# One aggregate of a four-network graph kernel moved to fp32 on the raw adjacency, and the last aggregate cut into a half and two quarters

## Chip, cores, metric

One core of a Trainium2 chip runs the kernel. The metric is the device time of one execution in microseconds. Over three runs the kernel before took 744.79 us in the median (743.3 to 747.1).

## What is computed

Eight graphs of 1024 nodes with 64 features each (`x`, 8 x 1024 x 64, and a dense 1024 x 1024 adjacency for each) go through four networks. After each one stands `x = layernorm(x + network(x))`. All is fp32, and cut to what matters here the reference is:

```python
# network 1
messages = adj @ x
dh = tanh(concat([x, messages]) @ W1 + b1) @ W2 + b2
# network 2
out = adj @ (x @ weight) + bias
# network 3 (network 4 is the same with other weights)
h = x @ W_embed
for i in range(3):
    h = relu(adj @ (h @ Wl[i] + bl[i]))
return (h @ W_proj + b_proj) * node_mask
```

So each graph needs eight products with its adjacency, one in network 1, one in network 2, and three in each of networks 3 and 4.

## The kernel before

The work of a graph is cut into eight steps `k` = 0 to 7, one for each product with the adjacency: k = 0 is network 1, k = 1 network 2, k = 2 to 4 network 3, k = 5 to 7 network 4. Two graphs are worked on together, in slots s = 0 and 1, and the text writes (k, s) for step k of slot s. There are four such pairs, u = 0 to 3, here called the first to the fourth pair. Nodes lie in eight chunks of 128 (`CH`), `HC` = 4 of them to a half. "Aggregate" is the product with the adjacency, "dense" one of the small products with weights.

**Two ways to multiply by the adjacency.** The raw adjacency of a graph arrives in one buffer `raw`, shared by both slots, in four slots of two chunks each (`load_raw`). Step 0 multiplies it directly: `aggregate_x` (L826) takes a chunk of `x_in` (128 x 64) as the stationary operand and sends 512 columns of `raw` past it, in plain fp32. The stationary has only 64 columns, so the two halves of the result go to two halves of the array's columns, rows 0 to 63 and 64 to 127 of one PSUM bank. Steps 1 to 7 take a split adjacency instead: ScalarE rounds `raw` to `a_hi` (L418) and VectorE writes the rest, `a_lo` (L572), both fp32r, which the array takes in one instruction instead of two. Their stationary operand is likewise a rounded part and a rest, side by side in `stat` or `xstat`: ScalarE's `round_xn` (L474) and VectorE's `split_stat` (L578). `aggregate` (L843, its matmul on L866) issues two matmuls for each chunk and half in the narrow steps (k = 1, 2, 5), three in the others. In step 1 rows 0 to 63 of the result hold the product of the rounded part, rows 64 to 127 that of the rest, and the weights stand twice in `w_whole`, one under the other, so that the dense product (`node_layer`, L759, its matmul on L764) adds them up.

**The order on TensorE** is written out by hand. `stage(k, s, ...)` (L874) issues the aggregate of (k, s) and puts the dense products of the step before it, which is of the other slot, at two places within it, which `DENSE_AT` gives as counts of matmuls. So while one slot aggregates, ScalarE copies the other slot's result out of PSUM (`take_aggregate`, L444), its dense product runs between two matmuls, and VectorE, ScalarE and GpSimd make the layer norm and the next stationary operand. The aggregate of (1, 1) took all its `a_hi` products ahead of its `a_lo` products, as VectorE finishes `a_lo` of the second graph late.

**The layer norm** behind steps 0, 1, 4 and 7 (VectorE's `norm`, L670) adds the residual (L637), ScalarE squares (L463), VectorE sums (L643), the root is taken on GpSimd (L353, L357) or on ScalarE (L468) with a reciprocal on VectorE (L664), VectorE scales (L667), and the next stationary operand is rounded and split. GpSimd's `residual` (L360, L377) adds the bias of the next step to `xn` in place, once `stat_ready` says that nobody needs `xn` without it.

**VectorE's order in a pair** (`pair`, L719): norm of (0, 1), then the splits of the second graph's adjacency for slots 1 to 3 (from the second pair on slot 1 ahead of the norm), then `finish` for (1, 0), (1, 1), (2, 0) and so on. **SyncE's queue** (L315) asks for the next pair's `raw` slots one after the other, each once its slot has been read and split, then for `x_in`, `node_in` and the masks, and stores each result.

**The end.** The last aggregate, (7, 1) of the fourth pair, has 48 matmuls of 512 columns, the first half's 24 and then the second half's. Behind it stand the second half's copy, dense product and norm, and the store of 256 KB.

Of the kernel before, what the change touches and what calls it, by code (L numbers as in the profile page):

```python
# [53 lines left out]
DENSE_AT |= {(0, 0): (4, 6), (0, 1): (5, 12), (7, 1): (6, 6), (1, 0): (5, 16), (1, 1): (5, 16)}  # L54
# [9 lines left out]
NARROW_K = (0, 1, 2, 5)  # L64
SUMMED_K = (2, 5)
ORDER = [(k, s) for k in range(8) for s in range(2)]

FILLS = [(k, s) for k in (2, 5) for s in range(2)]

def graph_networks(nc: bass.Bass, x, x_feat, adj_t, mask, weights, whole, biases, out):  # L70
    with ExitStack() as ctx:
# [112 lines left out]
        def n_stat(k, h, u):  # L184
            return u * 14 + (2 * (k - 1) + h + 1)
# [40 lines left out]

        def per_node(a, h=None):
# [12 lines left out]
        def stat_lo(s, k, h):  # L240
# [3 lines left out]
            return stat[s][:, h * HC:(h + 1) * HC, w:2 * w]  # L244

# [15 lines left out]
        def _(sp):  # L261
            def load_raw(s, u, slots=range(SLOTS)):
                b = batch(s, u)
                empty = s == 0 and begins(u)
                for j in slots:
                    if not empty:

                        if j < SLOTS - 1:
                            sp.wait_ge(raw_read[j], b)
                        else:  # L270
                            sp.wait_ge(agg_done[1 - s], n_agg(0, 1, u if s == 1 else u - 1))
                        sp.wait_ge(a_lo_ready[j], b)
                    sp.dma_start(raw[:, 2 * j:2 * j + 2, :], adj_t[b, :, 2 * j:2 * j + 2, :]).then_inc(raw_loaded[j], 16)

            def load_x(s, u):
                if not begins(u):

                    sp.wait_ge(x_centered[s], u)
                    sp.wait_ge(agg_done[s], n_agg(0, 1, u - 1))
                sp.dma_start(x_in[s][:], x[batch(s, u)]).then_inc(x_loaded[s], 16)  # L280
# [10 lines left out]
            def load_mask(s, u):  # L291
# [3 lines left out]
                sp.dma_start(mk[s][:], mask[batch(s, u)]).then_inc(mask_loaded[s], 16)  # L295

# [18 lines left out]
            def pair(u, more):  # L315
# [11 lines left out]
                store(1, u)  # L327
                if more:
                    load_mask(1, u + 1)
# [3 lines left out]
            sp.wait_ge(out_stored, 16 * B)  # L333

        @block.gpsimd
        def _(pool):
# [23 lines left out]
            def residual(s, u, k):  # L360
# [45 lines left out]
        def _(act):  # L406
# [37 lines left out]
            def take_aggregate(k, s, u, halves=range(2)):  # L444

                for h in halves:
                    act.wait_ge(agg_done[s], n_agg(k, h, u))
                    nc.scalar.activation(work[s][:, cols(h)], agg[s][:, cols(h)],  # L448
                                         ACT.Copy if k == 1 else ACT.Relu).then_inc(work_ready[s], 1)

# [25 lines left out]
            def norm(k, s, u):  # L476
# [8 lines left out]
                if k < 7:  # L485
# [33 lines left out]
            def pair(u, more):  # L519
# [37 lines left out]
                else:  # L557
                    for s in range(2):
                        finish(7, s, u)
                        norm(7, s, u)  # L560
# [5 lines left out]
        def _(dve):  # L566
# [8 lines left out]
            def split_stat(s, u, k, source, h):  # L575

                dve.wait_ge(stat_hi_ready[s], n_stat(k, h, u))
# [50 lines left out]
            def add_residual(k, s, u):  # L628

                dve.wait_ge(xb_ready[s], n_residual(k, u))  # L630
                for h in range(2):
# [3 lines left out]
                    else:  # L635
                        dve.wait_ge(node_done[s], n_node(k, 1 if k == 0 else h, u))
                        nc.vector.tensor_tensor(y(s, h), network_out(k, s, h), half_of(xn[s], h), ALU.add).then_inc(y_done[s], 1)  # L637
# [32 lines left out]
            def norm(k, s, u):  # L670
# [3 lines left out]
                if k < 7:  # L674
                    for h in range(2):
                        split_stat(s, u, k + 1, features_of(xn[s], k + 1, h), h)

# [41 lines left out]
            def pair(u, more):  # L719
                if not begins(u):  # L720
                    split_adj(1, u, range(1, 2))
                norm(0, 1, u)
                split_adj(1, u, range(1 if begins(u) else 2, SLOTS))
                for k, s in ORDER[2:-2]:
# [12 lines left out]
                else:  # L737
                    for s in range(2):
                        norm(7, s, u)
# [5 lines left out]
        def _(pe):  # L745
# [45 lines left out]
            def first_dense(k, s, u):  # L791
# [7 lines left out]
                for h in range(2):  # L799
# [7 lines left out]
                    else:  # L807
# [34 lines left out]

            def aggregate(k, s, u, start, stop):  # L843

                if k == 0:
                    aggregate_x(s, u, start, stop)
                    return
# [5 lines left out]
                if (k, s) == (1, 1):  # L853
                    steps = [(c, i, h) for i in range(len(terms)) for c in range(CH) for h in range(2)]
                else:
                    steps = [(c, i, h) for h in range(2) for c in range(CH) for i in range(len(terms))]
# [102 lines left out]
```

## Time and profile before

| | |
|---|---|
| median of three runs | 744.79 us |
| lowest, highest | 743.3, 747.1 us |
| the profiled execution's own time | 746.61 us |
| its span, from the first to the last instruction | 744.8 us |
| TensorE matmul busy | 727.4 us, 98% of the span, 3684 instructions |
| VectorE, ScalarE, GpSimd busy | 42%, 37%, 14% |
| mean granted TensorE clock, as a share of 2.4 GHz | 0.993 |
| DMA | 41.63 MB, 15.1% of the queues' time |

The profile shows one execution. A program's fp32 matmul appears as two instructions, an fp32r one as one. A matmul's time reaches from its start to its modelled end, and since matmuls are pipelined the next one starts earlier; what one costs is the distance from start to start. Times in the views count from the first instruction.

### The profile page before, as it was taken

To read this page: it belongs to the slowest core of one execution; us is meant where nothing else is said; L and a number is where in the kernel's file an instruction comes from. 1 tells how busy PE (TensorE), PEld (TensorE's weight loads), DVE (VectorE), ACT (ScalarE), POOL (GpSimd) and SP (SyncE) were. 2 spreads that over 40 slices of the span, in tenths; PEclk is the share of its full clock that TensorE was granted. 3 is DMA by queue.
4 is the path that set the end of the run, shared out by engine and by line. 5 is a ranking of instruction groups with operands and counts; after the bars stand their busy time and mean duration, and the time that the engine had idled before them with its cause. 6 is when DMAs were issued, how large, how long until landed. Compare 5 with 4: busy or idle time off the path is not lost.

```text
span 744.8 us, 8880 instructions
## 1 busy us (share of the span) xinstructions
PE 727.4 (98%) x3684; PEld 573.0 (77%) x3684; DVE 313.7 (42%) x532; ACT 279.1 (37%) x460; POOL 107.4 (14%) x113
## 2 busy tenths in 40 slices
PE   6989999999999999999999999999999999999996
PEld 1468888887658888888666888888856788888885
DVE  5674313423667322431657532232275742124213
ACT  5633312524355421441545432243255443125212
POOL 0351001000325100100035400100023520010000
PEclk9999999999999999999999999999999999999999
DMA  9750000000725000000243400000033000000000
GB/s 351 277 213 0 1 1 0 1 1 1 254 72 212 1 1 0 1 1 0 82 174 128 155 1 1 1 0 1 1 134 121 16 1 1 1 0 1 1 0 29
DMA packets 10105, 41.63 MB, mean 56 GB/s; under 512 B 2385, under 2 KB 2513, under 8 KB 5969
## 3 DMA queue, kind: packets, MB, share of 16 engines
q1 hardware_dynamic: 10064, 41.06, 15.1%
q8 instruction: 29, 0.48, 0.3%
q14 instruction: 12, 0.09, 0.0%
HBM read 38.96 MB, written 2.10 MB: 55 GB/s over the span
## 4 chain that ended last, share of the span: by engine, by line
PE 91%; DVE 3%; DMA 3%; POOL 1%; ACT 1%; issue 0%; SPq 0%; DVEq 0%
PE agg L866 68%; PE den L764 10%; PE agg L836 6%; PE agg L764 4%; DMA raw<-adj_t 3%; PE den L752 2%; DVE a_lo L572 1%; POOL ln_d L357 1%; PE agg L787 1%; PE den L777 1%; DVE ln_q L643 1%; ACT work L463 0%; DVE work L637 0%; DVE xn L667 0%; ACT a_hi L418 0%
## 5 line engine op out<-in xcount | busy, mean ns | idle before, releaser
L866 PE MATMUL agg<-a_hi,stat 128*128 128x512 f32 x1152 | 362.0, 394 | 0.5
L866 PEld LDWEIGHTS agg<-a_hi,stat 128*128 128x128 f32 x1152 | 212.8, 188 | 52.6 <-issue 8.1
L866 PE MATMUL agg<-a_lo,stat 128*128 128x512 f32 x640 | 240.4, 391 | 0.4 <-DVE a_lo L572 0.4
L866 PEld LDWEIGHTS agg<-a_lo,stat 128*128 128x128 f32 x640 | 120.0, 188 | 29.0 <-issue 3.2
L448 ACT ACTIVATE work<-agg 128x512 f32<-128x512 f32 x80 | 46.9, 597 | 182.4 <-PE agg L866 182.4
L866 PE MATMUL agg<-a_hi,xstat 128*128 128x512 f32 x256 | 101.5, 396 | 2.1 <-DVE xstat L578 2.1
L866 PE MATMUL agg<-a_lo,xstat 128*128 128x512 f32 x256 | 101.9, 398 | 0.0
L572 DVE TENSOR_TENSOR a_lo<-raw,a_hi 128x2048 fp32r<-128x2048 f32 x32 | 79.7, 2511 | 24.5 <-ACT a_hi L418 24.3
L764 PEld LDWEIGHTS den<-w_whole,work 128*128 128x128 f32 x640 | 78.9, 195 | 7.7 <-issue 4.9
L595 DVE TENSOR_TENSOR work<-den,bias 128x512 f32<-128x512 f32 x32 | 22.2, 692 | 142.1 <-PE den L764 142.1
L764 PE MATMUL den<-w_whole,work 128*128 128x64 f32 (+1 forms) x640 | 78.8, 277 | 0.0
L506 ACT ACTIVATE stat<-work 128x512 fp32r<-128x512 f32 x64 | 40.5, 632 | 87.8 <-DVE work L595 87.8
L836 PE MATMUL agg<-raw,x_in 128*64 128x512 f32 x256 | 61.2, 621 | 7.9 <-DMA raw<-adj_t 7.9
L418 ACT ACTIVATE a_hi<-raw 128x2048 fp32r<-128x2048 f32 x32 | 60.6, 1903 | 8.7 <-DMA raw<-adj_t 6.3
L377 POOL TENSOR_TENSOR xn<-xn,spare 128x512 f32<-128x512 f32 x16 | 20.6, 1287 | 299.7 <-DVE xstat L578 299.7
L463 ACT ACTIVATE work<-work 128x256 f32<-128x256 f32 x64 | 24.4, 418 | 99.1 <-DVE work L634 50.8
L866 PEld LDWEIGHTS agg<-a_hi,xstat 128*128 128x128 f32 x256 | 48.7, 190 | 12.9 <-DVE xstat L578 3.3
L866 PEld LDWEIGHTS agg<-a_lo,xstat 128*128 128x128 f32 x256 | 48.7, 190 | 9.7
L608 DVE TENSOR_TENSOR work<-den,mk 128x256 f32<-128x256 f32 x32 | 13.3, 423 | 97.8 <-PE den L764 97.8
L836 PEld LDWEIGHTS agg<-raw,x_in 128*64 128x64 f32 x256 | 17.8, 141 | 41.6 <-issue 37.9
L595 DVE TENSOR_TENSOR work<-agg,bias 128x512 f32<-128x512 f32 x32 | 22.2, 692 | 65.1 <-PE agg L764 65.1
L578 DVE TENSOR_TENSOR stat<-work,stat 128x512 fp32r<-128x512 f32 x64 | 44.0, 687 | 3.3
(61 smaller groups left out, 470.5 us busy)
## 6 DMA issues: line engine op xcount, KB each, us to landing
raw<-adj_t SPq DMA_DIRECT2D x32, 1024.0 KB, 5.0
x_in<-x SPq DMA_DIRECT2D x8, 256.0 KB, 5.5
node_in<-x_feat SPq DMA_DIRECT2D x16, 128.0 KB, 5.9
out<-spare SPq DMA_DIRECT2D x8, 256.0 KB, 2.0
w_whole<-whole SPq DMA_DIRECT2D x1, 352.0 KB, 9.3
bias<-biases SPq DMA_DIRECT2D x1, 352.0 KB, 9.6
work<-weights SPq DMA_DIRECT2D x1, 320.0 KB, 10.9
mk<-mask SPq DMA_DIRECT2D x8, 4.0 KB, 6.2
```

The costliest lines, as they stand in the source:

```text
L377: nc.gpsimd.tensor_tensor(xn[s][:], xn[s][:], term, ALU.add).then_inc(xb_ready[s], 1)
L418: nc.scalar.activation(a_hi[s][:, 2 * j:2 * j + 2], raw[:, 2 * j:2 * j + 2], ACT.Copy).then_inc(a_hi_ready[j], 1)
L448: nc.scalar.activation(work[s][:, cols(h)], agg[s][:, cols(h)], ACT.Copy if k == 1 else ACT.Relu).then_inc(work_ready[s], 1)
L463: nc.scalar.activation(sq(s, h), y(s, h), ACT.Square, scale=D ** -0.5).then_inc(ln_squared[s], 1)
L506: nc.scalar.activation(stat_hi(s, k + 1, h), node_form(work[s], h), ACT.Copy).then_inc(stat_hi_ready[s], 1)
L572: nc.vector.tensor_tensor(a_lo[s][:, 2 * j:2 * j + 2], raw[:, 2 * j:2 * j + 2], a_hi[s][:, 2 * j:2 * j + 2].bitcast(F32), ALU.subtract).th ...
L578: nc.vector.tensor_tensor(stat_lo(s, k, h), source, stat_hi(s, k, h).bitcast(F32), ALU.subtract).then_inc(stat_ready[s], 1)
L595: nc.vector.tensor_tensor(node_form(work[s], h), node_form(source, h), b_all, ALU.add).then_inc(msg_biased[s], 1)
L752: ins = nc.tensor.matmul(target[:, cols(h)], wt, src[:, cols(h)], start=(start and i == 0), stop=(stop and i == len(terms) - 1))
L764: ins = nc.tensor.matmul(target[:, out_at:out_at + width], work[s][:, c * P:(c + 1) * P], w_whole[:, at:at + width], start=True, stop=True)
L836: ins = nc.tensor.matmul(agg[s][rows(h), 0:HALF], x_in[s][:, c, :], raw[:, c, cols(h)], start=(c == 0), stop=(c == CH - 1))
L866: ins = nc.tensor.matmul(agg[s][:, cols(h)], stationary[:, c, at], src[s][:, c, cols(h)], start=(c == 0 and i == 0), stop=(c == CH - 1 and ...
```

## The change

**1. The aggregate of (1, 1) goes to the raw adjacency.** `ON_RAW` names the steps that use it; (1, 1) is new there. `aggregate_xn` is `aggregate_x` with `xn` of slot 1 in place of `x_in`: 16 fp32 matmuls in two column tiles instead of 32 fp32r ones. No stationary operand is made for it, so (0, 1) loses two ScalarE and two VectorE instructions, and TensorE waits for `ln_scaled` of (0, 1) instead of `stat_ready`. ScalarE's copy out of PSUM is one instruction instead of two, and the dense product is a `paired_layer` in which two tiles of 64 rows run side by side. As `xn` must now stay as it is until the aggregate is through, GpSimd writes `xn` plus bias to `x_in` of slot 1. The raw buffer must stay too: SyncE waits for `agg_done` of (1, 1) before it loads the next pair's first graph, and for the residual of (1, 1) before it loads `x_in` of slot 1.

**2. VectorE's order.** The splits of the second graph's adjacency now stand one each behind the norms of (0, 1), (1, 0) and (1, 1); the first to need them is (2, 1), which waits for `a_lo_ready`. The dense products of (1, 0) and (1, 1) stand behind 3 and 4 matmuls instead of 5 and 5.

**3. The last aggregate** comes in three parts (`PARTS`): four chunks of columns, two and two. Each has its matmuls, its copy out of PSUM, its dense product, its norm and its store. The quarters have matmuls of 256 columns, 24 each. Mask and residual are one VectorE instruction for each chunk of 64 columns.

```diff
-DENSE_AT |= {(0, 0): (4, 6), (0, 1): (5, 12), (7, 1): (6, 6), (1, 0): (5, 16), (1, 1): (5, 16)}
+DENSE_AT |= {(0, 0): (4, 6), (0, 1): (5, 12), (7, 1): (6, 6), (1, 0): (3, 3), (1, 1): (4, 4)}
+ON_RAW = ((0, 0), (0, 1), (1, 1))
+PARTS = [(0, HC), (HC, HC + 2), (HC + 2, CH)]
...
 def load_raw(s, u, slots=range(SLOTS)):
+                        if s == 0:
+                            sp.wait_ge(agg_done[1], n_agg(1, 1, u - 1))
...
 def residual(s, u, k):
-                pool.wait_ge(stat_ready[s], n_stat(k + 1, 1, u))
+                if (k + 1, s) in ON_RAW:
+                    pool.wait_ge(ln_scaled[s], n_node(k, 1, u))
+                else:
+                    pool.wait_ge(stat_ready[s], n_stat(k + 1, s, 1, u))
-                nc.gpsimd.tensor_tensor(xn[s][:], xn[s][:], term, ALU.add).then_inc(xb_ready[s], 1)
+                nc.gpsimd.tensor_tensor(biased(s, k + 1)[:], xn[s][:], term, ALU.add).then_inc(xb_ready[s], 1)
...
 def pair(u, more):   # VectorE
-                if not begins(u):
-                    split_adj(1, u, range(1, 2))
                 norm(0, 1, u)
-                split_adj(1, u, range(1 if begins(u) else 2, SLOTS))
-                for k, s in ORDER[2:-2]:
+                split_adj(1, u, range(1, 2))
+                norm(1, 0, u)
+                split_adj(1, u, range(2, 3))
+                norm(1, 1, u)
+                split_adj(1, u, range(3, SLOTS))
+                for k, s in ORDER[4:-2]:
                     finish(k, s, u)
...
+            def aggregate_xn(s, u, start, stop):
+                for n in list(range(CH * 2))[start:stop]:
+                    c, h = divmod(n, 2)
+                    if c % HC == 0 and h == 0:
+                        pe.wait_ge(ln_scaled[s], n_node(0, c // HC, u))
+                    ins = nc.tensor.matmul(agg[s][rows(h), 0:HALF], xn[s][:, c, :], raw[:, c, cols(h)],
+                                           start=(c == 0), stop=(c == CH - 1))
...
+                if k == 1 and (k, s) in ON_RAW:
+                    pe.wait_ge(work_ready[s], n_work(k, 1, u))
+                    for half in paired_layer(den[s], s, NODE_W[k]):
+                        half.then_inc(node_done[s], 1)
...
-                    if k == 1 and c % 2 == 0 and h == 0:
-                        pe.wait_ge((a_hi_ready if i == 0 else a_lo_ready)[c // 2], batch(s, u) + 1)
+                    if k == 1 + s and c % 2 == 0 and i == 0 and h == 0:
+                        pe.wait_ge(a_lo_ready[c // 2], batch(s, u) + 1)
...
 # TensorE, end of the last pair
-                    stage(7, 1, u, 7, 0, u)
-                    first_dense(7, 1, u)
+                    last_aggregate(u, 0, 0, 6)
+                    first_dense(7, 0, u)
+                    last_aggregate(u, 0, 6, None)
+                    last_aggregate(u, 1, 0, 10)
+                    last_dense(u, 0)
+                    last_aggregate(u, 1, 10, None)
+                    last_aggregate(u, 2, 0, 8)
+                    last_dense(u, 1)
+                    last_aggregate(u, 2, 8, None)
+                    last_dense(u, 2)
```

On TensorE, in the first pair, this stood from the first matmul of (1, 1) on (`agg<-a_hi,stat` is its aggregate, `den<-w_whole,work` the dense product of (1, 0)):

```order
L866 MATMUL agg<-a_hi,stat 128x512 [waits a_hi_ready0,stat_ready1]
L866 MATMUL agg<-a_hi,stat 128x512 x3
L866 MATMUL agg<-a_hi,stat 128x512 [waits a_hi_ready1]
L764 MATMUL den<-w_whole,work 128x64 [waits work_ready0,w_centered]
L764 MATMUL den<-w_whole,work 128x64 x3
L764 MATMUL den<-w_whole,work 128x64 [waits work_ready0]
L764 MATMUL den<-w_whole,work 128x64 x3
L866 MATMUL agg<-a_hi,stat 128x512 x3
```

Now it is the following, up to the first dense matmul of (1, 1); `agg<-raw,xn` is the new aggregate, `agg<-a_hi,xstat` that of (2, 0):

```order
L936 MATMUL agg<-raw,xn 64x512 [waits ln_scaled1]
L936 MATMUL agg<-raw,xn 64x512 x2
L847 MATMUL den<-w_whole,work 128x64 [waits work_ready0,w_centered]
L847 MATMUL den<-w_whole,work 128x64 x3
L847 MATMUL den<-w_whole,work 128x64 [waits work_ready0]
L847 MATMUL den<-w_whole,work 128x64 x3
L936 MATMUL agg<-raw,xn 64x512 x5
L936 MATMUL agg<-raw,xn 64x512 [waits ln_scaled1]
L936 MATMUL agg<-raw,xn 64x512 x7
L964 MATMUL agg<-a_hi,xstat 128x512 [waits stat_ready0]
L964 MATMUL agg<-a_lo,xstat 128x512
L964 MATMUL agg<-a_hi,xstat 128x512
L964 MATMUL agg<-a_lo,xstat 128x512
L870 MATMUL den<-w_whole,work 128x64 [waits work_ready1,w_centered]
```

The 32 split matmuls have become 16 raw ones, the only wait of (1, 1) is for `ln_scaled1`, and no `a_lo` is waited for ahead of (2, 0).

On VectorE, in the first pair, from the end of the norm of (0, 1) to the end of that of (1, 0), before:

```order
L667 TENSOR_TENSOR xn<-work,ln_d 128x256 [waits ln_rstd1] x2
L578 TENSOR_TENSOR stat<-xn,stat 128x4x64 [waits stat_hi_ready1] x2
L572 TENSOR_TENSOR a_lo<-raw,a_hi 128x2048 [waits a_hi_ready1]
L572 TENSOR_TENSOR a_lo<-raw,a_hi 128x2048 [waits a_hi_ready2]
L572 TENSOR_TENSOR a_lo<-raw,a_hi 128x2048 [waits a_hi_ready3]
L637 TENSOR_TENSOR work<-den,xn 128x256 [waits node_done0,xb_ready0]
L637 TENSOR_TENSOR work<-den,xn 128x256 [waits node_done0]
L643 TENSOR_REDUCE ln_q<-work 128x4 [waits ln_squared0] x2
L664 RECIPROCAL ln_d<-ln_d 128x4 [waits ln_std0] x2
L667 TENSOR_TENSOR xn<-work,ln_d 128x256 [waits ln_rstd0] x2
L578 TENSOR_TENSOR xstat<-xn,xstat 128x4x63 [waits stat_hi_ready0] x2
```

And now:

```order
L726 TENSOR_TENSOR xn<-work,ln_d 128x256 [waits ln_rstd1] x2
L631 TENSOR_TENSOR a_lo<-raw,a_hi 128x2048 [waits a_hi_ready1]
L696 TENSOR_TENSOR work<-den,xn 128x256 [waits node_done0,xb_ready0]
L696 TENSOR_TENSOR work<-den,xn 128x256 [waits node_done0]
L702 TENSOR_REDUCE ln_q<-work 128x4 [waits ln_squared0] x2
L723 RECIPROCAL ln_d<-ln_d 128x4 [waits ln_std0] x2
L726 TENSOR_TENSOR xn<-work,ln_d 128x256 [waits ln_rstd0] x2
L637 TENSOR_TENSOR xstat<-xn,xstat 128x4x63 [waits stat_hi_ready0] x2
L631 TENSOR_TENSOR a_lo<-raw,a_hi 128x2048 [waits a_hi_ready2]
L696 TENSOR_TENSOR work<-den,x_in 128x256 [waits node_done1,xb_ready1]
L696 TENSOR_TENSOR work<-den,x_in 128x256 [waits node_done1]
L702 TENSOR_REDUCE ln_q<-work 128x4 [waits ln_squared1] x2
```

The two `stat` splits of slot 1 are gone, and one `a_lo` split instead of three stands ahead of the norm of (1, 0).

On ScalarE, at the end of the program from the norm of (7, 0) on, before:

```order
L448 ACTIVATE work<-agg 128x512 [waits agg_done0] x2
L463 ACTIVATE work<-work 128x256 [waits y_done0] x2
L468 ACTIVATE ln_d<-ln_q,eps 128x4 [waits ln_sqsum0] x2
L448 ACTIVATE work<-agg 128x512 [waits agg_done1] x2
L463 ACTIVATE work<-work 128x256 [waits y_done1] x2
L468 ACTIVATE ln_d<-ln_q,eps 128x4 [waits ln_sqsum1] x2
```

And now:

```order
L516 ACTIVATE work<-work 128x256 [waits y_done0] x2
L521 ACTIVATE ln_d<-ln_q,eps 128x4 [waits ln_sqsum0] x2
L494 ACTIVATE work<-agg 128x512 [waits agg_done1,ln_scaled0]
L494 ACTIVATE work<-agg 128x256 [waits agg_done1]
L499 ACTIVATE work<-work 128x256 [waits y_done1]
L501 ACTIVATE ln_d<-ln_q,eps 128x4 [waits ln_sqsum1]
L499 ACTIVATE work<-work 128x128 [waits y_done1]
L501 ACTIVATE ln_d<-ln_q,eps 128x2 [waits ln_sqsum1]
L494 ACTIVATE work<-agg 128x256 [waits agg_done1]
L499 ACTIVATE work<-work 128x128 [waits y_done1]
L501 ACTIVATE ln_d<-ln_q,eps 128x2 [waits ln_sqsum1]
```

One copy of two has become three, and the second quarter's copy (the third) stands behind the first quarter's root.

## Rows read from the trace of the kernel before

**Rows 1.** The page, part 1: busy time, share of the span, instructions.

```profile
PE 727.4 (98%) x3684; PEld 573.0 (77%) x3684; DVE 313.7 (42%) x532; ACT 279.1 (37%) x460; POOL 107.4 (14%) x113
```

**Rows 2.** The waits of TensorE: who waited, for whom, us, times, longest.

```profile
PE agg L866 <- DVE xstat L578: 2.1, 1, 2.1
...
PE agg L866 <- DVE a_lo L572: 0.4, 1, 0.4
```

**Rows 3.** Windows: stretch, length, busy time per engine, then PEclk, DMA share, GB/s.

```profile
52.32:59.14 6.82, 6.82 (x26) 6.04 (x25) 2.20 (x8) 1.45 (x5) 2.06 (x2) 0.50 0.34 117
59.20:741.00 681.80, 679.59 (x3470) 544.69 (x3469) 273.37 (x467) 248.31 (x419) 90.80 (x89) 1.00 0.11 38
```

**Rows 4.** Timeline, first pair, TensorE: start us, us, engine, line, operation, count.

```profile
38.90 0.39 PE L866 MATMUL agg<-a_lo,stat 128*128 128x512 f32 x1
39.39 1.45 PE L866 MATMUL agg<-a_hi,stat 128*128 128x512 f32 x5
...
45.00 2.88 PE L866 MATMUL agg<-a_lo,stat 128*128 128x512 f32 x12
48.31 1.19 PE L866 MATMUL agg<-a_lo,stat 128*128 128x512 f32 x4 [0.43 <-DVE a_lo L572]
51.64 0.50 PE L866 MATMUL agg<-a_hi,xstat 128*128 128x512 f32 x1 [2.13 <-DVE xstat L578]
...
65.84 0.40 PE L752 MATMUL den<-feat_hi,w_hi 128*128 128x512 f32 x1
```

**Rows 5.** Timeline, first pair, VectorE between the norms of (0, 1) and (1, 0).

```profile
39.82 8.44 DVE L572 TENSOR_TENSOR a_lo<-raw,a_hi 128x2048 fp32r<-128x2048 f32 x3
...
48.18 0.74 DVE L637 TENSOR_TENSOR work<-den,xn 128x256 f32<-128x256 f32 x2
...
51.16 0.76 DVE L578 TENSOR_TENSOR xstat<-xn,xstat 128x252 fp32r<-128x252 f32 x2
```

**Rows 6.** Timeline, second pair, TensorE around the aggregates of (1, 1) and (2, 0).

```profile
219.55 0.39 PE L866 MATMUL agg<-a_lo,stat 128*128 128x512 f32 x1
219.87 1.11 PE L787 MATMUL agg<-w_whole,work 64*128 64x64 f32 x16
220.91 0.50 PE L866 MATMUL agg<-a_hi,stat 128*128 128x512 f32 x1
...
225.35 0.39 PE L866 MATMUL agg<-a_lo,stat 128*128 128x512 f32 x1
225.87 1.42 PE L866 MATMUL agg<-a_hi,stat 128*128 128x512 f32 x5
...
235.08 0.48 PE L866 MATMUL agg<-a_hi,xstat 128*128 128x512 f32 x1
...
236.31 1.89 PE L764 MATMUL den<-w_whole,work 128*128 128x64 f32 x16
238.01 0.48 PE L866 MATMUL agg<-a_lo,xstat 128*128 128x512 f32 x1
```

**Rows 7.** Timeline, TensorE, the raw aggregate of the second pair's (0, 0).

```profile
183.83 2.80 PE L836 MATMUL agg<-raw,x_in 128*64 128x512 f32 x12
186.56 2.00 PE L764 MATMUL den<-w_whole,work 128*128 128x64 f32 x16
188.48 4.51 PE L836 MATMUL agg<-raw,x_in 128*64 128x512 f32 x20
...
192.93 0.73 PE L866 MATMUL agg<-a_hi,stat 128*128 128x512 f32 x2
```

**Rows 8.** Timeline, the end of the program, all engines.

```profile
737.19 1.95 PE L764 MATMUL den<-w_whole,work 128*128 128x64 f32 x16
737.39 0.60 ACT L448 ACTIVATE work<-agg 128x512 f32<-128x512 f32 x1 [4.84 <-PE agg L866]
...
739.18 0.42 DVE L608 TENSOR_TENSOR work<-den,mk 128x256 f32<-128x256 f32 x1 [0.46 <-PE den L764]
...
742.39 0.34 SPq L299 DMA_DIRECT2D out<-spare  x1
```

More of the change, by code:

```diff
@@ L484, in norm @@
                         root(k, s, u, h)
-                if k < 7:
+                if k < 7 and (k + 1, s) not in ON_RAW:
                     for h in range(2):
@@ L557, in pair @@
                 else:
-                    for s in range(2):
-                        finish(7, s, u)
-                        norm(7, s, u)
+                    finish(7, 0, u)
+                    norm(7, 0, u)
+                    act.wait_ge(ln_scaled[0], n_node(7, 1, u))
+                    last_refill(u, 0)
+                    last_refill(u, 1)
+                    last_norm(u, 0)
+                    last_norm(u, 1)
+                    last_refill(u, 2)
+                    last_norm(u, 2)
             for u in range(PAIRS):
@@ L737, in pair @@
                 else:
-                    for s in range(2):
-                        norm(7, s, u)
+                    norm(7, 0, u)
+                    dve.wait_ge(ln_scaled[0], n_node(7, 1, u))
+                    for p in range(len(PARTS)):
+                        last_norm(u, p)
             for u in range(PAIRS):
@@ L846, in aggregate @@
                     aggregate_x(s, u, start, stop)
+                    return
+                if (k, s) in ON_RAW:
+                    aggregate_xn(s, u, start, stop)
                     return
@@ L872, in aggregate, with last_aggregate, last_dense @@
                         ins.then_inc(a_freed[s], 1)
+            def last_aggregate(u, p, start, stop):
+                c0, c1 = PARTS[p]
+                terms = [(a_hi, slice(0, P)), (a_hi, slice(P, 2 * P)), (a_lo, slice(0, P))]
+                steps = [(c, i) for c in range(CH) for i in range(len(terms))]
+                for c, i in steps[start:stop]:
+                    if p == 0 and c % HC == 0 and i == 0:
+                        pe.wait_ge(stat_ready[1], n_stat(7, 1, c // HC, u))
+                    src, at = terms[i]
+                    ins = nc.tensor.matmul(last_agg(p), stat[1][:, c, at], src[1][:, c, c0 * P:c1 * P],
+                                           start=(c == 0 and i == 0), stop=(c == CH - 1 and i == len(terms) - 1))
+                    if c == CH - 1 and i == len(terms) - 1:
+                        ins.then_inc(agg_done[1], 1)
+            def last_dense(u, p):
+                at = WHOLE_COL[NODE_W[7]]
+                pe.wait_ge(work_ready[1], n_work(7, 0, u) + p)
+                for i, c in enumerate(range(*PARTS[p])):
+                    ins = nc.tensor.matmul(last_den(p)[:, i * D:(i + 1) * D], work[1][:, c * P:(c + 1) * P],
+                                           w_whole[:, at:at + D], start=True, stop=True)
+                ins.then_inc(node_done[1], 1)
             def stage(k, s, u, k0, s0, u0):
```

78 lines of the change are left out of this document (64 added, 14 removed).

## The prediction, made before the changed kernel ran

> **What bounds the kernel now.** The page comes first: TensorE is busy for 98% of the span and no other engine for half of it [rows 1]. So the time is the sum of TensorE's distances from start to start, and three kinds of change count: fewer or cheaper matmuls, a wait of TensorE that goes, and its clock. The waits are next. Those that other engines cause behind the start-up are two, 0.4 us for `a_lo` and 2.1 us for `xstat`, each once in the whole run [rows 2]. Then the windows: the granted clock is 0.50 from 52.32 to 59.14 us and 1.00 from there to 741 [rows 3]. That is the lower level (1.2 GHz), right behind the two waits, and 6.82 us at half speed give 6.82 / 2 = 3.4 us that full speed would have saved. The timeline shows where it all comes from. In the first pair VectorE makes three `a_lo` splits in 8.44 us, TensorE waits for the last of them at 48.31, the norm of (1, 0) starts only behind them at 48.18, and so (2, 0) starts only at 51.64 [rows 4, 5]. In the later pairs one `a_lo` was made earlier, and the same place shows no wait but a gap of 0.3 us ahead of 225.87, where TensorE waits for slot 1's `stat` [rows 6]. The timelines of the third and fourth pair repeat the second's to within 0.05 us.
>
> **The aggregate of (1, 1), pairs two to four.** It ran from 225.87 to 235.08 with a dense product inside, 9.21 us [rows 6]. The nearest row for the new one is the raw aggregate of (0, 0), the same instructions with `x_in` for `xn`, also with a dense product of 16 instructions inside: 183.83 to 192.93, 9.10 us [rows 7]. So 16 raw matmuls (32 instructions) cost what 32 split ones cost; the arithmetic saves 0.11 us. The `stat` wait goes: the last matmul of (1, 0) starts at 225.35 and a change of kind costs 0.1 us (a matmul of 0.48 instead of 0.39) beyond its 0.23, so the new one starts at 225.68, 0.19 us earlier. `ln_scaled` of (0, 1) comes over 1 us before that, as `stat` needs a rounding and a split behind it. The dense product of (1, 1) took 1.70 us (236.31 to 238.01); a paired one takes 1.04 us (219.87 to 220.91) and starts 0.09 us late (219.55 + 0.23 against 219.87), so 1.13, and saves 0.55 us with rounding [rows 6]. Sum 0.11 + 0.19 + 0.55 = 0.85 us for each of three pairs, 2.55 us.
>
> **The first pair.** The last matmul of (1, 0) starts at 38.90 [rows 4], so (1, 1) starts at 39.23 and (2, 0) at 39.23 + 9.10 = 48.33, if `xstat` is there. (2, 0) takes 32 x 0.2275 = 7.28 us, the paired dense product 1.13 and two changes of kind 0.2, together 8.6; (2, 1) starts at 56.96. Before, eight matmuls of (2, 1) stand ahead of 65.84 [rows 4], so it started at 65.84 - 1.82 = 64.02. The gain is 7.06 us: 3.4 from the clock, 2.3 from the `xstat` wait with its change of kind, 0.6 from the `a_lo` wait, the rest as in the other pairs. It takes for granted that the clock stays up, since nothing between 29 and 57 us then lets TensorE wait for over 0.3 us; before, it fell behind 2.1 us of idleness.
>
> **Is `xstat` there?** VectorE is through with (0, 1) before 39.82, as its two splits behind it are gone. One `a_lo` costs 8.44 / 3 = 2.8 us at most, which includes GpSimd's use of the same memory [rows 5]: 42.6. The dense product of (1, 0) starts at 40.6 and its first half is there before that. From the residual (48.18) to the first matmul on `xstat` (51.64) it took 3.5 us [rows 4, 5]: 46.1, 2.2 us ahead of 48.33. The distances in the later pairs are the same. For (2, 1) the norm of (1, 1) starts 2.2 us into (2, 0), takes 3.7 and leaves 2.7 us; slot 3's `a_lo` is done at 8.7 us, and needed 12 matmuls into (2, 1), at 11.4. The dense product of (1, 1) needs ScalarE's copy, which starts 0.2 us behind the aggregate and takes 0.60 [rows 8]; four matmuls cover 1.0. All of it fits, the last by 0.2 us; a miss there would cost a few tenths for each pair.
>
> **The queues.** SyncE now asks for the next pair's `raw` behind (1, 1) and slot 3's late split, some 10 to 20 us later than before. The loads are wanted over 100 us later, when the pair ends, so I cost them at nothing. What is queued behind them (`x_in`, `node_in`, masks) is wanted no earlier. GpSimd's bias add moves 1 us forward. VectorE and ScalarE lose four small instructions a pair, beside other work: nothing.
>
> **The end of the program,** counted in the old times. The second half's 24 matmuls ended with 737.19 [rows 8], so the first part ends at 731.73. Then come two quarters of 24 matmuls of 256 columns, a form that the trace lacks. A 512-column one costs (2.88 - 0.39) / 11 = 0.226 us [rows 4], of which 512 columns at 2.4 GHz are 0.213; half the columns and the same rest give 0.120. The low end is 0.106, what one of the 16 dense instructions costs (1.70 / 16) [rows 6], which load weights of the same size for 64 columns. The high end is 0.226, if a quarter's matmul cost as much as a half's. I take 0.120, as the rows with few columns show that weights load within 0.106. Then the first quarter takes 24 x 0.12 + 0.95 for the dense product within it = 3.83, to 735.56, the second 2.88 + 0.53 = 3.41, to 738.97. Its copy needs ScalarE, which by the order stands behind the first quarter's root. That comes late: the first quarter's copy runs from 735.8 to 736.2, then the first part's square, sum, root, reciprocal and scaling take 1.9 us, and the quarter's own norm up to its root 1.4, which makes 739.5. So the copy ends at 739.9, four dense instructions and the way to VectorE take 0.7, and a norm of two chunks takes 2.0 (before 742.39 - 739.18 = 3.2 for the second half behind the first, one 256-column instruction 0.42 [rows 8]). The last store is issued at 742.6 instead of 742.39. From its issue to the end it was 744.8 - 742.39 = 2.4 us for 256 KB; for 64 KB I take off 0.1. Together 0.1 us slower; the ends are 0.3 faster (ScalarE's chain then decides) and 5.1 slower (48 x 0.106).
>
> By the Trainium skill, page TensorE: Matmul & The Clock Gate, section Back-to-back issue gap, matmuls follow each other at N / 2.4 + 2.5 ns, an estimate of 109 ns for 256 columns. The sum by it would be 0.3 us lower, no more, for ScalarE's chain. For 512 columns that rule gives 216 ns, where this trace has 226 to 228.
>
> **The sum.** -7.06 - 2.55 + 0.1 = -9.5 us. Against the profiled execution's own 746.61 us that is 737.1. The median of the runs, 744.79, is 1.8 lower than that execution, and less 9.5 it gives 735.3. But the runs before differ by 3.8 us, about the clock's 3.4, so the median run may have lost less of it, and then has less to gain. I take the middle, **736.2 us**. A measurement of this kernel can tell about 0.5% (3.7 us) from no change, so faster means below 741.1.
>
> **Rivals.**
> (A) The forecast, chance 0.70, 734.5 to 738.5.
> (B) The waits go, but the clock falls for about as long at another place, or `xstat` still comes late in the first pair. For: it fell once in a place with much traffic among engines. Against: 680 us in one piece at 1.00 [rows 3], and 2.2 us of slack. 736.2 + 3.4 = 739.6. Chance 0.11.
> (C) The quarters' matmuls cost as much as the halves': 736.2 + 5 = 741.2, just within no change. Against: the dense rows. Chance 0.08.
> (D) The wait only moves: with two `a_lo` splits now behind norms, (2, 1) waits for slot 2 or 3 in every pair. The change would then not do what it says. For: VectorE and GpSimd slow each other, 2.8 us for a split instead of 2.3. Against: 2.7 us of slack. It would cost 0.5 to 1 us a pair, 738 to 740. Chance 0.07.
> (E) Slower: the two column tiles of `agg<-raw,xn` don't run side by side. The 20 raw instructions of [rows 7] last 592 ns and more each and take 4.45 us together, so two at a time need 0.44. One after the other the 32 would cost 7 us more in each pair, 28 us in all, 764 us. It decides from 9.5 / 128 = 0.07 us more for each instruction, 0.30 instead of 0.22. Against: the same form with `x_in` is at 0.22 in every pair. Chance 0.04.
> The Trainium skill, same page, section Measured speedup vs the span model, has three column tiles reach 2.38 times the speed of one. By that share, 0.79, the raw matmuls would cost an estimated 1.8 us more for each pair, 743 us in all; [rows 7] show two tiles without such a loss.
>
> **How the numbers follow.** Below 741.1 lie A, B, D and half of C: 0.70 + 0.11 + 0.07 + 0.04 = 0.92. No change has the other half of C, 0.04. Slower has E, 0.04. The range takes in A with both ends of the median's question, B and D: 734.0 to 740.5, 0.88 of the cases less what their own ranges miss.
>
> **What would show it.** In the new profile: no wait of TensorE for `a_lo` or `xstat` in the first pair; (2, 0) at 48.3 and the first `den<-feat_hi,w_hi` at 58.8 us; clock 1.00 from the start-up to the end; `agg<-raw,xn` with 32 instructions and a dense product in 9.1 us; 0.85 us less between the same places of two later pairs; 128x256 matmuls 0.12 us apart; the last store issued 0.2 us later against the last pair's start than before. The prediction is wrong if the clock falls again, if TensorE waits in (2, 0) or (2, 1), or if the quarters cost over 0.15 us a matmul.

## The result, and the profile after

The changed kernel takes 739.89 us in the median of six runs (739.72 to 741.47). Over the six runs beside it the kernel before took 746.5 us (743.3 to 747.1), and the ratio is 0.9924 with a 95% interval of 0.9904 to 0.9944. It is faster by 0.8%, where 1.15% was forecast (736.2 against 744.79), and the time of 736.2 us was missed by 3.7 us. The measured time lies in the prediction's widest range (734.0 to 740.5), but outside its own case A (734.5 to 738.5). It lies where the prediction had put its rivals B (739.6) and D (738 to 740), though neither of them happened. In a second job (experiment 1) the median was 740.29 us and the ratio 0.992 (0.9897 to 0.9943). The profiled execution took 741.47 us, its span 739.7 us.

The page of the changed kernel, busy time, and what TensorE waited for (who, for whom, us, times, longest):

```profile
PE 725.2 (98%) x3708; PEld 554.2 (75%) x3708; DVE 304.6 (41%) x531; ACT 274.7 (37%) x451; POOL 115.2 (16%) x113
```

```profile
PE agg L923 <- DMA raw<-adj_t: 8.9, 4, 6.4
PE den L860 <- ACT node_in L462: 0.8, 1, 0.8
PE den L991 <- ACT work L494: 0.6, 1, 0.6
```

The waits for `a_lo` and `xstat` [rows 2] are gone. What is left is the start's waits for the first adjacency, 8.9 us in this execution, and a new wait of 0.6 us for ScalarE's copy behind the very last aggregate. The windows of the first pair and of the rest show the clock (after the busy times: PEclk, DMA share, GB/s):

```profile
38.00:60.00 22.00, 22.00 (x112) 13.77 (x111) 15.11 (x27) 9.45 (x21) 13.26 (x8) 1.00 0.39 150
60.00:740.00 680.00, 674.84 (x3467) 527.97 (x3465) 265.73 (x468) 243.24 (x410) 94.93 (x88) 1.00 0.11 41
```

It stays at the upper level (2.4 GHz) where it had been at 0.50 for 6.82 us [rows 3]. The timeline of TensorE around (1, 1) in the first pair, and then in the second:

```profile
39.70 0.39 PE L964 MATMUL agg<-a_lo,stat 128*128 128x512 f32 x1
40.02 1.93 PE L936 MATMUL agg<-raw,xn 128*64 128x512 f32 x6
41.88 2.00 PE L847 MATMUL den<-w_whole,work 128*128 128x64 f32 x16
43.81 6.22 PE L936 MATMUL agg<-raw,xn 128*64 128x512 f32 x26
49.96 0.50 PE L964 MATMUL agg<-a_hi,xstat 128*128 128x512 f32 x1
...
60.45 0.40 PE L835 MATMUL den<-feat_hi,w_hi 128*128 128x512 f32 x1
...
220.43 1.93 PE L936 MATMUL agg<-raw,xn 128*64 128x512 f32 x6
222.29 2.00 PE L847 MATMUL den<-w_whole,work 128*128 128x64 f32 x16
224.22 6.22 PE L936 MATMUL agg<-raw,xn 128*64 128x512 f32 x26
230.37 0.50 PE L964 MATMUL agg<-a_hi,xstat 128*128 128x512 f32 x1
```

Nothing waits in either pair, and still the stage of (1, 1) takes 40.02 to 49.96 and 220.43 to 230.37, 9.94 us, where the raw aggregate of (0, 0) with its dense product took 9.10 [rows 7]. Both have 32 raw and 16 dense instructions. The difference is in how they are cut: 12 and 20 raw instructions there, 6 and 26 here. The 6 take 1.86 us up to the dense product. Run two at a time they would be three steps of 0.43 us, 1.28, and with 0.17 for the change of kind 1.45.

VectorE in the first pair, to be held against [rows 5]:

```profile
39.74 2.29 DVE L631 TENSOR_TENSOR a_lo<-raw,a_hi 128x2048 fp32r<-128x2048 f32 x1
...
43.09 0.42 DVE L696 TENSOR_TENSOR work<-den,xn 128x256 f32<-128x256 f32 x1 [1.07 <-PE den L847]
...
46.57 0.76 DVE L637 TENSOR_TENSOR xstat<-xn,xstat 128x252 fp32r<-128x252 f32 x2
```

The norm of (1, 0) now waits for TensorE (1.07 us) and not for VectorE's own splits, and `xstat` is complete at 47.3, 2.6 us ahead of its use at 49.96. The end of the program:

```profile
729.28 0.40 PE L981 MATMUL agg<-a_hi,stat 128*128 128x256 f32 x2
729.52 0.28 PE L981 MATMUL agg<-a_lo,stat 128*128 128x256 f32 x1
...
733.15 4.83 SPq L325 DMA_DIRECT2D out<-spare  x3
...
734.21 0.29 ACT L501 ACTIVATE ln_d<-ln_q,eps 128x2 f32<-128x2 f32 x1 [0.35 <-DVE ln_q L748]
734.41 0.36 ACT L494 ACTIVATE work<-agg 128x256 f32<-128x256 f32 x1
...
734.83 0.66 PE L991 MATMUL den<-w_whole,work 128*128 128x64 f32 x4 [0.64 <-ACT work L494]
```

Two `a_hi` matmuls of 256 columns take 729.52 - 729.28 = 0.24 us, 0.12 each. The last copy starts behind the root, at 734.41.

Where the 5.1 us of span between the two profiled executions went, cut at the same instructions:

| stretch | before | after | difference |
|---|---|---|---|
| start to the first matmul of (1, 1), first pair | 39.39 | 40.02 | +0.63 |
| from there to the first `den<-feat_hi,w_hi` | 26.45 | 20.43 | -6.02 |
| to the dense product of (7, 0), last pair (725.84, 721.05) | 660.00 | 660.60 | +0.60 |
| to the end | 18.96 | 18.65 | -0.31 |

The first row is the start, which waits for loads (38.79 in experiment 1). The third row is the disappointment: it holds three aggregates of (1, 1), and the forecast had 2.55 us less there. In experiment 1 the same stretch took 660.13 us, so 0.5 of its 0.60 is this one execution's. So the gain comes from the first pair, all but the 0.3 us at the end.

### The profile page after: what moved, and what is told of

Same layout as the page of the kernel before. It is cut to its first block, busy times and chain, and to the rows that moved or that the text cites. A ratio compares the mean times of both kernels' runs of the same rounds, so it can differ in the third digit from the quotient of the medians.

```text
span 739.7 us, 8926 instructions
## 1 busy us (share of the span) xinstructions
PE 725.2 (98%) x3708; PEld 554.2 (75%) x3708; DVE 304.6 (41%) x531; ACT 274.7 (37%) x451; POOL 115.2 (16%) x113
## 4 chain that ended last, share of the span: by engine, by line
PE 95%; DMA 3%; DVE 1%; ACT 1%; SPq 0%; issue 0%; DVEq 0%
PE agg L964 66%; PE den L847 9%; PE agg L923 6%; PE agg L936 4%; PE agg L847 4%; DMA raw<-adj_t 3%; PE den L835 2%; PE agg L981 1%; PE den L860 1%; PE agg L870 1%; PE den L870 1%; DVE a_lo L631 0%; ACT a_hi L452 0%; PE den L991 0%; SPq L296 0%
## 5 line engine op out<-in xcount | busy, mean ns | idle before, releaser
L964 PE MATMUL agg<-a_hi,stat 128*128 128x512 f32 x1056 | 335.4, 394 | 0.0
L964 PEld LDWEIGHTS agg<-a_hi,stat 128*128 128x128 f32 x1056 | 195.5, 188 | 47.2 <-issue 8.1
L964 PE MATMUL agg<-a_lo,stat 128*128 128x512 f32 x560 | 218.7, 390 | 0.0
L964 PEld LDWEIGHTS agg<-a_lo,stat 128*128 128x128 f32 x560 | 105.1, 188 | 25.1 <-issue 3.2
L487 ACT ACTIVATE work<-agg 128x512 f32<-128x512 f32 x70 | 41.8, 596 | 179.9 <-PE agg L964 179.9
L631 DVE TENSOR_TENSOR a_lo<-raw,a_hi 128x2048 fp32r<-128x2048 f32 x32 | 73.0, 2288 | 25.3 <-ACT a_hi L452 25.1
L411 POOL TENSOR_TENSOR xn<-xn,spare 128x512 f32<-128x512 f32 x16 | 35.9, 2244 | 289.5 <-DVE xstat L637 289.5
L847 PEld LDWEIGHTS den<-w_whole,work 128*128 128x128 f32 x560 | 67.1, 191 | 10.1 <-issue 8.1
L847 PE MATMUL den<-w_whole,work 128*128 128x128 f32 (+1 forms) x560 | 68.1, 275 | 0.0
```

The costliest lines, as they stand in the source:

```text
L411: nc.gpsimd.tensor_tensor(biased(s, k + 1)[:], xn[s][:], term, ALU.add).then_inc(xb_ready[s], 1)
L631: nc.vector.tensor_tensor(a_lo[s][:, 2 * j:2 * j + 2], raw[:, 2 * j:2 * j + 2], a_hi[s][:, 2 * j:2 * j + 2].bitcast(F32), ALU.subtract).th ...
L847: ins = nc.tensor.matmul(target[:, out_at:out_at + width], work[s][:, c * P:(c + 1) * P], w_whole[:, at:at + width], start=True, stop=True)
L964: ins = nc.tensor.matmul(agg[s][:, cols(h)], stationary[:, c, at], src[s][:, c, cols(h)], start=(c == 0 and i == 0), stop=(c == CH - 1 and ...
```

## The experiments

Experiments 1 to 4 ran on one chip in one job, 5 to 7 in a second, 8 and 9 in a third. Each ratio is to the kernel before in the same job. "The changed kernel" is the base of each edit.

**1. The changed kernel again.** No edit.

> The changed kernel once more, beside the next three on one chip. Every theory expects the same time as theirs to be measured against: ratio about 0.991 to the kernel before, the aggregate of (1, 1) with its dense product 9.94 us from its first matmul to the first one on xstat, 6 instructions in 1.86 us and 26 in 6.15 us.

740.29 us, ratio 0.992. The stage took 9.94 us as before. From the first `den<-feat_hi,w_hi` of the first pair (59.22) to that of the second (239.51) it was 180.29 us. That is the changed kernel's period; its own profile above had 180.41 (60.45 to 240.86).

**2. Four raw matmuls ahead of the dense product.**

```diff
-... (1, 0): (3, 3), (1, 1): (4, 4)}
+... (1, 0): (4, 4), (1, 1): (4, 4)}
```

> The dense product of (1, 0) stands behind 4 raw matmuls instead of 3. Theory (a broken couple): the two column tiles run side by side only as neighbours in the order, three matmuls leave the fourth's partner alone on both sides of the dense product, and that costs two slots of 0.43 us. With 4 the aggregate takes 9.1 us again, 8 instructions in 1.9 and 24 in 5.3, in every pair, and the whole gains 4 x 0.85 = 3.4 us against the changed kernel (ratio to before about 0.987). Rival 1 (the raw aggregate with xn is slower as such, since GpSimd and VectorE read xn at the same time): 9.9 us stays, ratio as for the changed kernel. Rival 2 (a later dense product delays the norm of (1, 0) and xstat): the gain is lost in a wait ahead of (2, 0).

737.01 us, ratio 0.9876 (0.9853 to 0.9899). The timeline of the first pair, and in it the same cuts as above:

```profile
38.81 1.94 PE L936 MATMUL agg<-raw,xn 128*64 128x512 f32 x8
40.68 2.00 PE L847 MATMUL den<-w_whole,work 128*128 128x64 f32 x16
42.61 5.37 PE L936 MATMUL agg<-raw,xn 128*64 128x512 f32 x24
...
58.37 0.40 PE L835 MATMUL den<-feat_hi,w_hi 128*128 128x512 f32 x1
...
237.78 0.40 PE L835 MATMUL den<-feat_hi,w_hi 128*128 128x512 f32 x1
```

Eight instructions now take 1.87 us up to the dense product, as long as six did, and the other 24 take 5.4 where 26 took 6.2. The period is 179.41, 0.88 less than in experiment 1. From (1, 1)'s first matmul to 58.37 it is 19.56 us, where the changed kernel has 20.43. Four times 0.87 is 3.5 us; the medians differ by 3.3. Rival 1 is out, as `xn` and its readers are the same. So is rival 2, as no wait came.

**3. Two ahead of it.**

```diff
+... (1, 0): (2, 2), (1, 1): (4, 4)}
```

> The dense product of (1, 0) stands behind 2 raw matmuls. Theory of the broken couple: 9.1 us as with 4, unless ScalarE's copy of the second half is late (it ends 0.7 us behind the start of the aggregate, the dense product would start at 1.0), so 3.4 us faster than the changed kernel. Rival 1: 9.9 us. Rival 2 (position, not parity): better than with 4, which would be better than with 5 by as much again.

736.93 us, ratio 0.9876 (0.9851 to 0.9901), the same as with four:

```profile
38.98 1.08 PE L936 MATMUL agg<-raw,xn 128*64 128x512 f32 x4
39.99 2.00 PE L847 MATMUL den<-w_whole,work 128*128 128x64 f32 x16
41.91 6.23 PE L936 MATMUL agg<-raw,xn 128*64 128x512 f32 x28
```

**4. Five ahead of it.**

```diff
+... (1, 0): (5, 5), (1, 1): (4, 4)}
```

> The dense product of (1, 0) stands behind 5 raw matmuls, an odd number again. Theory of the broken couple: 9.9 us as with 3, 10 instructions in 2.7 us (three slots of two) and 22 in 5.3, same total as the changed kernel to 0.2 us. Rival 1: also 9.9. Rival 2 (position): slower than the changed kernel by what 4 differed from it.

740.75 us, ratio 0.9926 (0.9903 to 0.995), the changed kernel's time to 0.5 us:

```profile
38.74 2.79 PE L936 MATMUL agg<-raw,xn 128*64 128x512 f32 x10
41.46 2.00 PE L847 MATMUL den<-w_whole,work 128*128 128x64 f32 x16
43.39 5.37 PE L936 MATMUL agg<-raw,xn 128*64 128x512 f32 x22
```

Up to the dense product 4, 6, 8 and 10 instructions take 1.01, 1.86, 1.87 and 2.72 us: steps of 0.85 us from even cut to even cut, and 6 cost what 8 do. Four moments of the changed kernel's first pair show how the instructions run:

```profile
40.02 0.65 PE L936 MATMUL agg<-raw,xn 128*64 128x512 f32 x2
...
40.93 1.02 PE L936 MATMUL agg<-raw,xn 128*64 128x512 f32 x2
...
43.81 0.65 PE L936 MATMUL agg<-raw,xn 128*64 128x512 f32 x2
...
49.01 1.02 PE L936 MATMUL agg<-raw,xn 128*64 128x512 f32 x2
```

At 40.02 and 43.81 two instructions, one of each column tile, start 0.01 us apart; the next two follow 0.48 us later, and two more each 0.43 us. At 40.93, the last ahead of the dense product, and at 49.01, the last of the aggregate, the two instructions of one matmul start 0.43 us apart with nothing beside them. Each program matmul is two instructions. So a couple of matmuls, one of each tile, is four instructions in 0.85 us, and one matmul alone needs the 0.85 us too. The partner of the lone matmul at 40.93 is not alone behind the dense product, as the expectation of experiment 2 had it: at 43.81 it runs beside the next chunk's first matmul, every couple from there on is shifted by one, and the last matmul of the aggregate is left over. An odd cut makes two odd stretches, 3 and 13 matmuls here, and each has one matmul without a partner: nine steps of 0.85 us instead of eight. Even or odd decides, not the position, and the two of a couple need not be of one chunk.

**5. VectorE's old order in the first pair.**

```diff
                 norm(0, 1, u)
-                split_adj(1, u, range(1, 2))
+                split_adj(1, u, range(1, SLOTS if begins(u) else 2))
                 norm(1, 0, u)
-                split_adj(1, u, range(2, 3))
+                if not begins(u):
+                    split_adj(1, u, range(2, 3))
```

The third split likewise.

> The changed kernel, but in the first pair VectorE makes all three adjacency splits ahead of the norm of (1, 0), as before; the later pairs stay. Theory (the order of VectorE gave the first pair's gain, and the clock fell because TensorE waited there): the splits end at about 47.5 us, the norm makes xstat ready at about 51.2, TensorE waits some 1.2 us ahead of (2, 0) instead of none; 1.2 us slower than the changed kernel if the clock stays up at that wait, 4 to 5 us slower if it falls to 0.5 as it did behind 2.1 us. Rival (the clock falls in the first pair by chance of the start, whatever TensorE waits for): the wait costs 1.2 us, and the clock is as in the changed kernel. Rival (raw alone gave the gain): no wait, same time.

743.76 us over ten runs (742.02 to 745.73), ratio 0.9963 (0.9947 to 0.998). The wait and the windows behind it:

```profile
51.09 0.50 PE L966 MATMUL agg<-a_hi,xstat 128*128 128x512 f32 x1 [1.51 <-DVE xstat L637]
```

```profile
50.00:52.00 2.00, 0.91 (x4) 0.67 (x4) 1.24 (x4) 1.24 (x3) 0.48 (x1) 1.00 0.64 168
53.07:56.49 3.42, 3.42 (x13) 2.67 (x12) 2.53 (x8) 1.66 (x5) 0.94 (x1) 0.50 1.00 419
```

TensorE waits 1.5 us and runs at the lower level (1.2 GHz) for 3.42 us behind it, which costs 1.7. The loss against experiment 1 is 3.5 us in the medians of two jobs, and 2.7 against experiment 7, which ran in the same job and has the changed kernel's first pair. Expected were 1.2 or 4 to 5: the wait was 0.3 us longer and the low stretch half as long as I had put it. The rival by which raw alone gave the gain is out.

**6. Three splits in a row in every pair.**

```diff
                 norm(0, 1, u)
-                split_adj(1, u, range(1, 2))
+                split_adj(1, u, range(1, SLOTS))
                 norm(1, 0, u)
-                split_adj(1, u, range(2, 3))
                 norm(1, 1, u)
-                split_adj(1, u, range(3, SLOTS))
```

> The changed kernel with VectorE's three splits ahead of the norm of (1, 0) in every pair. Theory: a wait of about 1.2 us ahead of (2, 0) in each of the four pairs, 5 us slower than the changed kernel with the clock up, so about as slow as the kernel before, and up to 3.4 us more for each pair in which the clock falls. Rival (VectorE's order does not matter, as the later pairs had no wait before): same time as the changed kernel but for the first pair.

748.6 us over ten runs (746.64 to 751.3), ratio 1.0027 (1.0005 to 1.0048). This is the order of the kernel before in the first pair only. In its later pairs the split for slot 1 stood ahead of the norm of (0, 1) and two splits behind it, and TensorE did not wait. So the run shows what three splits in a row cost the raw aggregate, enough to make it 0.3% slower than the kernel before; the raw aggregate with the old order of the later pairs was not run. TensorE waits 6.0 us in four waits of 1.5:

```profile
PE agg L962 <- DVE xstat L637: 6.0, 4, 1.5
```

```profile
50.00:52.00 2.00, 0.91 (x4) 0.67 (x4) 1.23 (x4) 1.24 (x3) 0.48 (x1) 1.00 0.67 176
52.00:60.00 8.00, 8.00 (x48) 6.56 (x47) 4.06 (x11) 2.73 (x8) 4.17 (x4) 1.00 1.01 423
```

The profiled execution of this kernel took 746.72 us, at the low end. Its first pair is that of experiment 5 to 0.01 us, with the same wait at the same place, and the clock does not fall behind it or anywhere up to the end (mean 0.999). The ten runs have mean clocks from 0.994 (751.3 us) to 0.999 (746.72). Of the 20 executions of experiments 5 and 6 ten have a mean clock of 0.996 or less. Of the 43 executions of kernels without the wait (the changed kernel and experiments 1 to 4 and 7 to 9) none has less than 0.997, so the rival by which the clock falls whatever TensorE waits for is out. The wait is what the clock falls behind, but it does not decide alone: the same instructions with the same wait lose 1.7 us in one execution and nothing in another. What tips it these runs do not show.

**7. The last aggregate in two halves again.** The third part of the change is taken back whole: `stage(7, 1, u, 7, 0, u)` and `first_dense(7, 1, u)` on TensorE, and the old norms and store.

> The changed kernel without its third part: the last aggregate in two halves, one copy, product, norm and store for each as before. Theory (the three parts gave 0.3 us: from the first matmul of the last aggregate to the end 20.3 us before, 20.0 after): 20.3 us from there to the end, 0.3 us slower than the changed kernel, less than a measurement can tell. Rival (the parts are worth 1 us or more, hidden by the later start of this execution): over 21 us. Rival (they cost): under 20.

741.11 us, ratio 0.9941 (0.992 to 0.9962), not to be told from the changed kernel's 0.992. From the dense product of (7, 0) (719.93) to the end of the span (738.9) it is 18.97 us, as in the kernel before (18.96), and 18.65 in experiment 1 (719.35 to 738.0). The last store is issued at 736.48, 16.55 us behind that dense product; in experiment 1 it was 16.58. So the three parts bring the last issue no earlier, and the 0.3 us is the store's own: 2.4 us from issue to the end with 256 KB, 2.1 with 64. The theory's 0.3 us holds, and both rivals are out.

**8. Whole couples, and the last copy ahead of a root.** Besides the edit of experiment 2:

```diff
-                    last_norm(u, 1)
-                    last_refill(u, 2)
-                    last_norm(u, 2)
+                    last_square(u, 1)
+                    last_refill(u, 2)
+                    last_root(u, 1)
+                    last_square(u, 2)
+                    last_root(u, 2)
```

> The changed kernel with the dense product of (1, 0) behind 4 raw matmuls, and at the end the second quarter's copy ahead of the first quarter's root on ScalarE. Theory: 3.4 us less than the changed kernel from the whole couples (736.9 us was measured for that alone), and 0.3 us less at the end, since the copy (it began 0.3 us after its quarter was through) stood behind the root; from the first matmul of the last aggregate to the end 19.7 us instead of 20.0. Rival: the last root and reciprocal of the first quarter come later by the copy's 0.36 us and delay its store and, through VectorE's order, the second quarter's norm: no gain at the end, or a loss of 0.1 us.

736.93 us, ratio 0.989 (0.987 to 0.991); the median is that of experiment 2. At the end:

```profile
729.65 0.38 ACT L494 ACTIVATE work<-agg 128x256 f32<-128x256 f32 x1 [0.36 <-PE agg L987]
729.93 0.29 ACT L504 ACTIVATE ln_d<-ln_q,eps 128x2 f32<-128x2 f32 x1
730.08 0.66 PE L997 MATMUL den<-w_whole,work 128*128 128x64 f32 x4 [0.47 <-ACT work L494]
```

The copy is released by TensorE now. From the dense product of (7, 0) (716.47) to the end (734.9) it is 18.4 us, 0.2 less than in experiment 1; 0.3 was expected. The medians cannot show so little.

**9. Four, three and one chunks.**

```diff
-PARTS = [(0, HC), (HC, HC + 2), (HC + 2, CH)]
+PARTS = [(0, HC), (HC, CH - 1), (CH - 1, CH)]
```

> As the run before, but the last aggregate is cut into four, three and one chunks instead of four, two and two. It prices fp32r matmuls of 384 and of 128 columns. Theory (a matmul costs its columns at 2.4 GHz and 0.013 us, but never less than the load of its weights, 0.106): 0.173 us and 0.107 us, 6.8 us with the products within for both parts instead of 5.8, and 0.4 us less behind them (one chunk's copy, product and norm, a smaller store): about 0.5 us slower than the run before. Rival (half the columns, half the price again): 0.067 us for 128 columns, 0.5 us faster than the theory says, as fast as the run before.

One run, 737.49 us. Three matmuls of 128 columns take 0.33 us, three of 384 columns 0.52, from start to start:

```profile
722.37 0.51 PE L987 MATMUL agg<-a_hi,stat 128*128 128x384 f32 x2
722.71 0.34 PE L987 MATMUL agg<-a_lo,stat 128*128 128x384 f32 x1
722.89 0.52 PE L987 MATMUL agg<-a_hi,stat 128*128 128x384 f32 x2
...
727.73 0.39 PE L987 MATMUL agg<-a_hi,stat 128*128 128x128 f32 x2
727.95 0.27 PE L987 MATMUL agg<-a_lo,stat 128*128 128x128 f32 x1
728.06 0.39 PE L987 MATMUL agg<-a_hi,stat 128*128 128x128 f32 x2
```

That is 0.11 and 0.173 us a matmul (0.107 and 0.173 expected), and the rival's 0.067 is out. From the dense product of (7, 0) (716.45) to the end (735.7) it is 19.25 us, 0.8 more than in experiment 8, where 0.5 was expected. Where the other 0.3 went stays open.

## Why the prediction was wrong, step by step

**The step that failed** is "the aggregate of (1, 1), pairs two to four": it took the raw aggregate of (0, 0) in [rows 7], 9.10 us, as the nearest row for the new stage, "the same instructions ... also with a dense product of 16 instructions inside". The row was cut behind 12 instructions, which are three whole couples (a couple is one matmul of each column tile), and the new aggregate is cut behind 6, one and a half. The stage takes 9.94 us. The prediction saw the price of an unpaired tile (its rival E has "two at a time need 0.44") and the cut (the order listing has `x2`, the dense product and `x5` behind the first matmul), and did not put them together. Its three signs of being wrong (the clock, a wait in (2, 0) or (2, 1), the quarters) all stayed away; of its other signs the 9.1 us and the 0.85 us of a later pair failed, and with the 9.1 us the times of (2, 0) and of the first `den<-feat_hi,w_hi`. The 0.85 us gained in a later pair by its own count was 0.11 + 0.19 + 0.55, and the broken couple costs 0.84 to 0.88. The period shows it: 180.24 us before (65.84 to 246.08), 180.29 in experiment 1, 179.41 with whole couples, so the 0.85 was there and was spent. Experiments 2 to 4 show this; rival E was the right mechanism for one matmul in each stretch, not for all. Four pairs lost 3.5 us, and 736.2 + 3.5 = 739.7 is the measured 739.9 to 0.2 us. That it comes so close is in part luck, as the base of 736.2 was a middle between two and the end came 0.4 us better. Against the profiled execution, 746.61 - 9.5 + 3.5 - 0.4 makes 740.2, its start was 0.63 us later, and of the 0.6 us still missing to 741.47 the later pairs' 0.5 is this execution's own.

**The first pair.** (2, 0) was forecast 9.10 us behind the aggregate's start and came 9.94 behind it. With whole couples the way from the aggregate's first matmul to the first `den<-feat_hi,w_hi` takes 19.56 us, the forecast's 58.8 - 39.23 = 19.6. In experiment 2 (2, 0) starts at 47.91, 9.10 us behind 38.81 as worked out, and `xstat` is complete 1.8 us before it, where 2.2 was worked out. The path to it was another one: the prediction had VectorE's split release the norm of (1, 0), and it was the dense product on TensorE (the 1.07 us above), as the split took 2.29 us and not 2.8. Experiment 5 shows that this pair's gain hangs on VectorE's order.

**The clock.** It stayed up once TensorE had no such wait, as forecast: all twelve executions of the changed kernel have a mean clock of 0.998 or more. That its price counts in full against the median was the doubt of the prediction's sum, and it was well placed. In experiment 1's job the kernel before took 743.65 to 744.47 us in the four executions with a mean of 0.998, and 746.8 to 748.6 in the seven at 0.991 to 0.994. The median, 747.15, is one of the seven; against the four the changed kernel gains some 3.9 us, against the seven some 7.

**The end.** 0.12 us for a matmul of 256 columns was right. The high end, 0.226, was far from it. The chain on ScalarE was as described: the copy stood behind the root (experiment 8). 0.1 us slower was forecast and it was 0.3 faster: the last issue came no later (16.58 us against 16.55) where 0.2 was forecast, and the smaller store lands 0.35 us sooner where I took off 0.1. By the Trainium skill, page TensorE: Matmul & The Clock Gate, section Back-to-back issue gap, a matmul of 256 columns would follow the one before by an estimated 109 ns, by a formula that the section gives for matmuls without their weight loads. The trace has 0.12 us, so the rows' rate was the better one.

**The rivals.** B, C and D did not come about: the clock did not fall, the quarters had no high price, and TensorE did not wait in (2, 1). The queues cost nothing, though SyncE asks for the next pair's `raw` only from 50.10 us on in the first pair, instead of 32.48.

## What to carry to other kernels

When small matmuls run side by side on two tiles of the array, they pay only as neighbours: put other work between them only behind an even number of them, and look for odd numbers in the table that says where it goes. A row of the same instructions is a price only if it is cut as yours will be. And look at what a short wait of TensorE can bring with it: here 1.5 to 2.1 us of waiting brought half speed behind it that cost up to 3.4 us more in some executions and none in others, so a kernel without the wait is also the steadier one.

## What was not expected of the hardware

A lone matmul's two instructions hold the array for 0.85 us, as long as a couple's four, and its partner, which comes 16 dense instructions later, does not come forward into the free half; it runs beside whichever matmul of the other tile stands next to it (the trace of the changed kernel, and experiments 1 to 4). The Trainium skill, page TensorE: Matmul & The Clock Gate, section The mechanism, has matmuls of different tiles overlap while start and end follow the program's order. The traces agree.

An fp32r matmul costs its columns at 2.4 GHz and about 0.013 us for 256, 384 and 512 columns (0.12, 0.173, 0.226 us), but 0.11 us at 128, where the columns alone would be 0.053. The 16 dense instructions of 64 columns with weights of the same size start 0.11 us apart as well (in the changed kernel, from the second on); the prediction's 0.106 was 1.70 us over 16, in which the first took less.

VectorE's `a_lo` split takes 2.28 us alone. In experiment 6 three in a row beside two of GpSimd's additions take 8.43 us, 1.6 more than three alone: the first split keeps its 2.29 us, while the addition that starts 0.2 us behind it takes 3.01 us, and the second and third split take 3.2 and 3.1. With one split each behind the norms the mean of all 32 is 2.29 us in the changed kernel's page, where it was 2.51 before.
